# One operand of VectorE's one-hot comparisons and weighing moved to PSUM; el gathers unrolled, straight into place, 32 of 46 steps on GpSimd

### What does this kernel compute?

```python
# x (6250, 256), src and dst (100000,), dst sorted
feat = (h @ W_gat).reshape(N, 8, 32)
el = jnp.sum(feat * attn_l, axis=-1)
er = jnp.sum(feat * attn_r, axis=-1)
e = jax.nn.leaky_relu(el[src] + er[dst], 0.2)
m = jax.ops.segment_max(e, dst, num_segments=N)
e = jnp.exp(e - m[dst])
s = jax.ops.segment_sum(e, dst, num_segments=N)
a = e / s[dst]
msg = feat[src] * a[:, :, None]
out = jax.ops.segment_sum(msg, dst, num_segments=N)
...
sm = jax.nn.softmax(key, axis=1)
lam = jnp.einsum('bnd,bne->bde', sm, value)
...
x = x + shared_expert(layernorm(x)) + routed_experts(layernorm(x))
```

### Which lines change?

In `collect`, the 49 pairs of one-hot comparisons against dst take the row of 0 to 127 from a PSUM bank (f32) and not from SBUF (bf16); the comparisons for the el picks (L668, L670) are left as they were. The el gathers lose their loop, the copy of indices and the copy out of the staging tile: each of 544 indirect DMAs writes its column of `el_of_edge` itself, with one wait at the end, and 32 steps go this way (28 before), 14 by one-hot products. In `flow`, the comparison reads the row from a PSUM bank of its own, and the weighing reads the edge weights from the same bank, where one added copy per tile (128x144) puts them. The bank is taken from the result of the shared expert, which has one buffer where it had two; its first matmul now waits for the result of the tile before.

```diff
--- before.py
+++ after.py
@@ -49,7 +49,7 @@
 COLS = 17
 STEPS = STRIP // COLS
 assert STEPS * COLS == STRIP and STEPS % 2 == 0
-GATHERED = 28
+GATHERED = 32
 GJ = 2
 GE = GJ * P
 PER = 9
@@ -444,7 +444,6 @@
     st = ExitStack()
     sb = lambda *a: k.sb(st, *a)
     src = sb("src_strips", [P, STRIP], I32)
-    idx, got = sb("gather_index", [P, 2, COLS], I32), sb("gathered_el", [P, 2, COLS, H])
     dst_i, lo_i = sb("dst_int", [P, STRIP], I32), sb("dst_part", [P, STRIP], I32)
 
     lo, hi, iotab = sb("dst_lo", [P, NT * COLS], BF16), sb("dst_hi", [P, NT * COLS], BF16), sb("iota_bf16", [P, P], BF16)
@@ -466,11 +465,12 @@
     pp = [k.ps(st, f"pP{b}", [P, 512]) for b in range(2)]
     ph = k.ps(st, "pHist", [P, 512])
     px = k.ps(st, "pX", [P, 512])
-    g_land = [k.sem(f"p2_gathered{b}") for b in range(2)]
-    (ld, pad, z, kt_mm, key_done, kt_mx, nb_s, exp_done, et_done, e2_done, acc_done, oh_done, hist_mm, kept, own, own_p,
+    iotap = px[:, 0:P]
+    landed = k.sem("p2_gathered")
+    (ld, pad, z, kt_mm, key_done, kt_mx, nb_s, exp_done, et_done, e2_done, acc_done, oh_done, hist_mm, own, own_p,
      own_a, tail_pe, tail_v, idx_done, sd_s) = (
         k.sem("p2_" + n) for n in ("loaded", "padded", "zeros", "keys", "keys_again", "keys_max", "bias", "exp",
-                                   "exp_transposed", "exp_staged", "accumulated", "onehots", "histogram", "el_kept",
+                                   "exp_transposed", "exp_staged", "accumulated", "onehots", "histogram",
                                    "dve", "pool", "act", "tail_pe", "tail_dve", "index", "lam_sd"))
 
 
@@ -538,27 +538,9 @@
             load_strips(pool, src, ins["src"], idx_done)
             pool.wait_ge(idx_done, 48)
 
-            def gathers(s, b):
-                pool.tensor_copy(idx[:, b, :], src[:, ds(s * COLS, COLS)]).then_inc(own_p, 1)
-                pool.wait_ge(own_p, s + 2)
-                settle(pool, k.passed)
-                for c in range(COLS):
-                    pool.indirect_dma_start(got[:, b, c, :], None, k.el_d[:, :],
-                                            IndexOn(ap=idx[:, b, c:c + 1], axis=0)).then_inc(g_land[b], 16)
-
-            def keep(s, b, n):
-                pool.wait_ge(g_land[b], 16 * COLS * n)
-                pool.tensor_copy(k.el_e[:, ds(s * COLS, COLS), :], got[:, b, :, :]).then_inc(kept, 1)
-                pool.wait_ge(kept, s + 1)
-
-            for b in range(2):
-                gathers(b, b)
-            with pool.Fori(1, GATHERED // 2) as i:
-                for b in range(2):
-                    keep(2 * i + b - 2, b, i)
-                    gathers(2 * i + b, b)
-            for b in range(2):
-                keep(GATHERED - 2 + b, b, GATHERED // 2)
+            for c in range(GATHERED * COLS):
+                pool.indirect_dma_start(k.el_e[:, c, :], None, k.el_d[:, :], IndexOn(ap=src[:, c:c + 1], axis=0)).then_inc(landed, 16)
+            pool.wait_ge(landed, 16 * GATHERED * COLS)
 
         @block.vector
         def _(dve):
@@ -571,6 +553,7 @@
             dve.wait_ge(ld, 16 * 12)
 
             link(dve.tensor_copy(iotab[:, :], k.iota[:, :]))
+            link(dve.tensor_copy(iotap, k.iota[:, :]))
             link(dve.tensor_single_scalar(lo_i[:, :], dst_i[:, :], P - 1, ALU.bitwise_and))
             link(dve.memset(lo[:, STRIP:NT * COLS], 0.0))
             link(dve.memset(hi[:, STRIP:NT * COLS], float(PAD_DST >> 7)))
@@ -602,9 +585,9 @@
             def dst_onehots(s, b, rows, i):
 
                 dve.wait_ge(hist_mm, freed(s))
-                dve.tensor_tensor(oh_lo[:, b, :, :], iotab[:, :].unsqueeze(1).broadcast_to([P, COLS, P]),
+                dve.tensor_tensor(oh_lo[:, b, :, :], iotap.unsqueeze(1).broadcast_to([P, COLS, P]),
                                   lo[:, ds(s * COLS, COLS)].unsqueeze(2).broadcast_to([P, COLS, P]), ALU.is_equal)
-                dve.tensor_tensor(oh_hi[:, b, :, :], iotab[:, 0:NT].unsqueeze(1).broadcast_to([P, COLS, NT]),
+                dve.tensor_tensor(oh_hi[:, b, :, :], iotap[:, 0:NT].unsqueeze(1).broadcast_to([P, COLS, NT]),
                                   hi[:, ds(s * COLS, COLS)].unsqueeze(2).broadcast_to([P, COLS, NT]),
                                   ALU.is_equal).then_inc(oh_done, 1)
 
@@ -1238,10 +1221,13 @@
     pt = k.ps(st, "pT", [P, 512])
     pl = pt[:, DK * P:DK * P + X]
     ph = [k.ps(st, f"pH{j}", [P, 512]) for j in range(2)]
-    py = [k.ps(st, f"pY{b}", [P, 512]) for b in range(2)]
+    py, pv = k.ps(st, "pY", [P, 512]), k.ps(st, "pDve", [P, 512])
+    iotap = pv[:, 0:P]
+    wp = [pv[:, (b + 1) * PER * GJ * H:(b + 2) * PER * GJ * H].rearrange("p (n h) -> p n h", h=H) for b in range(2)]
     rec_in, base_in, x2n_st, late_st, y_st = ([k.sem(f"p5_{n}{b}") for b in range(2)] for n in (
         "records", "base", "x2n_stored", "late_stored", "result_stored"))
     feat_in = [k.sem(f"p5_feat{q}") for q in range(BATCH)]
+    wp_done = k.sem("p5_weights_in_psum")
     (zero, ld, tab_in, rel_s, made, ex_done, mm_done, sum_done, u_done, mv_done, sd_done, xn_done, tr_done, x2t_done, lg_mm, lg_done,
      up, gl, dn, y_s, own, own_r, own_y, x2_st) = (k.sem("p5_" + n) for n in (
         "zero", "loaded", "table", "in_tile", "weighted", "weights", "products", "sums", "x2", "mv", "sd", "x2n", "turned", "x2T",
@@ -1396,7 +1382,8 @@
             dve.sem_inc(y_s, C2)
             dve.memset(agg[:, :, :], 0.0).then_inc(zero, 1)
             dve.memset(k.logits[:, :, :], 0.0).then_inc(zero, 1)
-            dve.wait_ge(zero, 2)
+            dve.tensor_copy(iotap, k.iota[:, :]).then_inc(zero, 1)
+            dve.wait_ge(zero, 3)
             dve.wait_ge(tab_in, 48)
             dve.wait_ge(ld, 32)
             dve.wait_ge(k.shared_in, 64)
@@ -1407,17 +1394,20 @@
                 dve.tensor_tensor(rel[:, p.b, :, :], rec[:, p.b, :, :].rearrange("p g (j r) -> p g j r", j=GJ)[:, :, :, H],
                                   gt[:, ds(PER * p.t, PER)].unsqueeze(2).broadcast_to([P, PER, GJ]), ALU.subtract).then_inc(rel_s, 1)
                 dve.wait_ge(rel_s, p.t + 1)
+                dve.tensor_copy(wp[p.b], rec[:, p.b, :, :].rearrange("p g (j r) -> p (g j) r", j=GJ)[:, :, 0:H]).then_inc(wp_done, 1)
 
             def weigh(p, q):
                 n, r = 3 * p.t + q, (p.b + q) % 2
+                if q == 0:
+                    dve.wait_ge(wp_done, p.t + 1)
                 dve.wait_ge(mm_done, 3 * (n + 1))
-                dve.tensor_tensor(oh[:, r, :, :], k.iota[:, :].unsqueeze(1).broadcast_to([P, COLS_B, P]),
+                dve.tensor_tensor(oh[:, r, :, :], iotap.unsqueeze(1).broadcast_to([P, COLS_B, P]),
                                   rel[:, p.b, BATCH * q:BATCH * (q + 1), :].rearrange("p g j -> p (g j)").unsqueeze(2).broadcast_to([P, COLS_B, P]),
                                   ALU.is_equal)
                 dve.wait_ge(feat_in[q], 16 * COLS_B * (p.t + 1))
                 dve.tensor_tensor(wt[:, r, :, 0:D].rearrange("p n (h c) -> p n h c", h=H),
                                   feat[:, q, :, :].rearrange("p n (h c) -> p n h c", h=H),
-                                  rec[:, p.b, BATCH * q:BATCH * (q + 1), :].rearrange("p g (j r) -> p (g j) r", j=GJ)[:, :, 0:H].unsqueeze(3).broadcast_to([P, COLS_B, H, HD]),
+                                  wp[p.b][:, COLS_B * q:COLS_B * (q + 1), :].unsqueeze(3).broadcast_to([P, COLS_B, H, HD]),
                                   ALU.mult).then_inc(made, 1)
 
             def add(p, q):
@@ -1463,7 +1453,7 @@
 
             def result(p):
                 dve.wait_ge(dn, p.t + 1 + C2)
-                Chain(dve, own_y, p.t)(dve.tensor_tensor(yb[:, :], py[p.b][:, 0:D], k.b_down[:, X, :], ALU.add))
+                Chain(dve, own_y, p.t)(dve.tensor_tensor(yb[:, :], py[:, 0:D], k.b_down[:, X, :], ALU.add))
                 if not p.first:
                     dve.wait_ge(y_st[p.b], 16 * p.i)
                 dve.tensor_tensor(y[:, p.b, :].unsqueeze(1), yb[:, :].unsqueeze(1), agg[:, ds(p.t, 1), 0:D], ALU.add).then_inc(y_s, 1)
@@ -1538,9 +1528,9 @@
 
             def second_layer(p, c):
                 if c == 0:
-                    pe.wait_ge(y_s, p.t + 1)
+                    pe.wait_ge(y_s, p.t + C2)
                     pe.wait_ge(gl, 2 + 2 * p.t + 2)
-                last = nc.tensor.matmul(py[p.b][:, 0:D], ht[:, p.b, c * P:(c + 1) * P], k.w_down[:, X, c, :], start=c == 0, stop=c == FK - 1)
+                last = nc.tensor.matmul(py[:, 0:D], ht[:, p.b, c * P:(c + 1) * P], k.w_down[:, X, c, :], start=c == 0, stop=c == FK - 1)
                 if c == FK - 1:
                     last.then_inc(dn, 1)
 
```

### What does the profiler show before the change?

The page is one execution under the profiler, slowest core; times in us unless marked ns, Lnnn a source line. Parts: engine busy times, 40 slices in busy tenths (PEclk is TensorE's granted clock), DMA queues, the critical chain, the costliest instruction groups (busy, mean ns, idle before and its releaser), DMA issues. The chain is left out here.

```text
span 3406.6 us, 56485 instructions
## 1 busy us (share of the span) xinstructions
PE 2576.5 (76%) x14146; PEld 1999.9 (59%) x14147; DVE 1646.0 (48%) x2858; ACT 714.6 (21%) x2076; POOL 2031.6 (60%) x2068
## 2 busy tenths in 40 slices
PE   4578789996680477777777666654399999999995
PEld 3347634442450366666666544443398999999995
DVE  4559856664577466666666655654211111111111
ACT  2313212221010022222222100000132333333331
POOL 1378877777620777777777777773471444434442
PEclk8899889998685788989899777776699999999997
DMA  4200000000342554444444444456233666666565
GB/s 160 70 3 2 2 4 3 3 3 3 72 133 84 153 155 121 112 116 111 114 115 112 125 114 117 121 109 81 46 55 93 182 185 178 178 182 183 178 179 156
DMA packets 271056, 350.29 MB, mean 103 GB/s; under 512 B 129774, under 2 KB 210725, under 8 KB 270067
## 3 DMA queue, kind: packets, MB, share of 16 engines
q0 software_dynamic: 82960, 152.40, 19.7%
q1 hardware_dynamic: 153707, 172.71, 17.2%
q10 hardware_dynamic: 34328, 24.51, 2.6%
HBM read 296.50 MB, written 59.34 MB: 104 GB/s over the span
## 5 line engine op out<-in xcount | busy, mean ns | idle before, releaser
L1325 POOL DMA_INDIRECT group_feat<-feat_rows,group_records x882 | 971.2, 1101 | 426.4 <-issue 267.0
L1511 PE MATMUL pSum<-group_weighted,group_onehot 128*128 128x264 f32 x1764 | 613.6, 517 | 494.0 <-DVE node_sums L1430 384.8
L1511 PEld LDWEIGHTS pSum<-group_weighted,group_onehot 128*128 128x128 f32 x1764 | 441.4, 258 | 630.8 <-DVE node_sums L1430 288.5
L546 POOL DMA_INDIRECT gathered_el<-el_rows,gather_index x476 | 521.0, 1095 | 159.2 <-issue 136.5
L1931 PE MATMUL pY<-w_down,hiddenT 128*128 x2016 | 455.8, 379 | 0.0
L1891 ACT ACTIVATE hiddenT<-pH,b_up 128x128 f32<-128x128 f32 x1008 | 287.5, 369 | 587.1 <-PE pH L1923 587.0
L1841 DVE TENSOR_TENSOR result_plus_bias<-pY,b_down_rows 128x256 f32<-128x256 f32 x126 | 53.5, 424 | 737.6 <-PE pY L1931 731.8
L1418 DVE TENSOR_TENSOR group_weighted<-group_feat,group_records 128x1536 f32<-128x1536 f32 x147 | 258.5, 1758 | 311.1 <-DMA group_feat<-feat_rows,group_records 310.6
L1931 PEld LDWEIGHTS pY<-w_down,hiddenT 128*128 128x128 f32 x2016 | 373.5, 190 | 45.6
L1923 PE MATMUL pH<-tokensT,w_up_of_block 128*128 128x128 f32 x3360 | 394.0, 276 | 2.8 <-DMA w_up_of_block<-in_L_ffn_W1p 2.8
L1802 POOL DMA_INDIRECT sum_rows<-result,sum_index x105 | 168.5, 1605 | 367.8 <-DVE result L1851 188.0
(11 more groups left out here) (384 smaller groups left out, 3421.3 us busy)
## 6 DMA issues: line engine op xcount, KB each, us to landing
w_up_of_block<-in_L_ffn_W1p SPq DMA_DIRECT2D x105, 1024.0 KB
group_feat<-feat_rows,group_records POOLq DMA_INDIRECT x882
w_down<-in_L_ffn_W2p ACTq DMA_DIRECT2D x8, 1024.0 KB
gathered_el<-el_rows,gather_index POOLq DMA_INDIRECT x476, 2.3
group_records<-edge_rows SPq DMA_DIRECT2D x441, 10.0 KB
out<-sum_rows POOLq DMA_DIRECT2D x5, 1248.0 KB, 14.1
xn<-in_x SPq DMA_DIRECT2D x4, 1536.0 KB
feat_rows<-feat_stage SPq DMA_DIRECT2D x48, 128.0 KB
```

The lines of the kernel that those rows point to most:

```text
L546: pool.indirect_dma_start(got[:, b, c, :], None, k.el_d[:, :], IndexOn(ap=idx[:, b, c:c + 1], axis=0)).then_inc(g_land[b], 16)
L1325: pool.indirect_dma_start(feat[:, q, n, :], None, k.feat_d[:, :], IndexOn(ap=rec[:, p.b, BATCH * q + n // GJ, c:c + 1].bitcast(I32), axis= ...
L1511: last = nc.tensor.matmul(ps[u % BATCH][:, 0:GF], oh[:, r, n, :], wt[:, r, n, :], start=j == 0, stop=j == GJ - 1)
```

### How fast was the old version?

| what | value |
|---|---|
| median of three runs | 3394.0 us |
| profiled execution, its own time / its span | 3408.32 us / 3406.6 us |
| busy over the span | PE 76%, POOL 60%, DVE 48%, ACT 21% |
| el gathers (L546), 476: first and last start | 155.1 and 866.1 us |
| last copy of gathered el (L551); first work of `scan` | 868.44 and 874.8 us |
| one-hots of the histogram (L605), 49: first and last start | 227.5 and 401.3 us |
| one-hots of the el picks (L668): first start; last picked el (L685) | 438.4 and 818.4 us |
| feature gathers (L1325), 882: first and last start | 1102.3 and 2355.9 us |
| L1325 idle: "issue" / edge records, before the first | 267.0 us in 876 gaps / 159.4 us |
| L1418 waits for the features | 310.6 us in all, 115 times |
| granted clock, 1120 to 2100 us | 0.85 |

### What was expected?

GpSimd's gathers and their gaps were taken to bound flow, and GpSimd to end collect. From 3394 us, less 100 in flow and 11 in collect, with experts untouched, came 3283 us, between 3250 and 3325.

### Faster or slower?

New time over old: 0.9646, so faster.

The change takes the kernel from 3394.4 to 3276.6 us (medians of four runs each; the 3394.0 us above was the median of the first three; 3264.5 to 3289.2 us after): a ratio of 0.9646, 95% interval [0.9598, 0.9695], 118 us.

The account below looks back on a forecast made before the run.

Parts of the forecast that it names:

- Who bounds flow, and by what: Flow: GpSimd issuing 882 gathers, 971.2 us plus 267 us of gaps, together 1238 of 1254 us.
- the gap of 0.30 us per gather: Flow: the idle time between GpSimd's feature gathers, claimed to stay at 0.30 us each.
- How much of the stretch goes: Flow: gather time above 0.95 us each, 133 us in all; 100 to 110 laid to comparison and weighing, to be removed.
- the rest: Flow: the part of the 133 us of gather stretch laid to comparisons and updates that stay as they are.
- VectorE's slack: Flow: about 2.1 us a batch, shrinking by 0.7; hides added copy and single result bank, costing a little gain.
- Collect: Ends with GpSimd: 54 and about 40 us go, 68 more gathers cost 85; end near 857 us, minus 11 us.
- The way to the other side: Flow: PSUM operand read at half speed, 2.7 us more in 147 batches, kernel near 3470 us; chance of slower 0.03.

### Why was the prediction right, and what was mis-sized in it?

**The main cause.** GpSimd's indirect DMAs of feature rows set the pace of flow, and VectorE's comparison and weighing held them up. With one operand of each in PSUM the 882 gathers take 840.0 us and not 971.2, and flow from first to last gather shrinks from 1253.6 to 1134.9 us. With the flow part of the change alone the time was 0.9669 of before (112 us less), with the whole change 0.9646 (118 us less). With the weighing alone put back to two SBUF operands 104 of these came back, with the comparison alone 38.

A page of the Trainium skill states the rule. SBUF — State Buffer, section "Who interferes with whom", says that a VectorE instruction with two SBUF inputs contends with a GpSimd instruction that reads SBUF, and one with at most one SBUF input, outside the two-port modes, does not. The traces agree for gathers whose indices lie in SBUF: beside a 1.76 us weighing from SBUF alone a gather takes 1.59 us, beside the same weighing with a PSUM operand 0.94 us. The same page, in its section "SBUF: two separate sides", says that whichever instruction starts first has the shared ports for its whole length and the other is fully blocked. The first half agrees with the trace before: a gather that started 0.07 us ahead of a comparison of 2.41 us was not held. The second half does not: the comparison was not held by that gather either, and took its usual 2.41 us.

**Who bounds flow, and by what.** I forecast that gathers and their gaps fill the stage (1238 of 1254 us; the 16 us left are one wait before the last tile's first gather, so of the 159.4 us that gathers waited for edge records 142.1 and not all came before the first). Right: 840.0 + 265.3 us of 1134.9 after, and the gap of 0.30 us per gather stayed, as forecast.

**How much of the stretch goes.** I forecast 100 to 110 of 133 us for the two instructions, and that VectorE's smaller slack would eat a little: minus 100 us in flow. This term was mis-sized. 131.2 us went. In the trace before 125 us lay behind these two (98.9 and 26.0) and only 6 us behind the small updates, where 23 to 33 had been set aside for the rest. The other 6 us are within what the gathers differ by between traces of the same code (5 us). Flow became 118.7 us shorter in this pair of traces, and 112 us with the flow part alone: 12 to 19 more than forecast.

**VectorE's slack.** The forecast was that the added copy of weights (0.31 us per tile) and the single result bank hide in it. VectorE's waits for features fell from 310.6 to 195.1 us and did not vanish. GpSimd's waits between feature gathers, beyond the plain gap, rose from 16 to 27 us, and that is why 131 us less of gathers made flow only 119 us shorter. Of the 27 us, 20.7 are one wait before the last tile's first gather, where 16.0 stood before, and 6.7 one wait for edge records early in flow. With copy and single bank in place but the weighing's weights in SBUF, these waits were 14.5 us: the copy and the bank did hide, and the waits grew because the gathers run faster.

**Collect.** I forecast 54 us less in the histogram, 40 less for the copies and the waits between steps, 85 more for 68 more gathers, an end near 857 us and 11 us gained. With the histogram's row alone put back into SBUF the last gather started 55.2 us later. In the change it moved by 7.1 us: 68 more gathers cost 85 us, 56 us of stretch went (52 of it behind the histogram's comparisons), 35 us of gaps went, and the first gather started 1 us earlier. The 35 us are two terms: the 27 gaps between steps had been 46 us longer than plain ones, and the unrolled code has four gaps of 3.1 to 3.3 us, 11.5 us that were not forecast. Scan's first work came only 5.6 us earlier, half of the 11 forecast. With collect's part alone the time was 0.9988 of before, 95% interval [0.9964, 1.0012]: the 92 us that GpSimd's side gained went, but for 7, to the four steps that it took over. VectorE was done at 740 us, as forecast (735), and then stood idle to 869 us; with 28 steps on GpSimd, not 32, scan began 21.5 us earlier in its trace, but the time did not differ measurably (ratio to before 0.963 [0.9566, 0.9694]).

**The way to the other side.** That VectorE might read the broadcast PSUM operand at half the speed: it did not. The weighing took 1758 ns before and 1751 after, the comparison 956 and 952.

**The sum.** 3283 us was forecast and 3276.6 measured. Flow was set 12 to 19 us too low and collect 4 to 5 us too high, which would give 3268 to 3276 us; what is left is within the spread of the runs after (3264.5 to 3289.2 us). That the sum came within 7 us is in part luck, as the two errors have opposite signs and the runs scatter by more. The two traces differ by 140 us, of which 11.5 around scan are not shown to be the change's.

### What carries over to other kernels?

Where GpSimd issues DMAs on the critical path, look in the timeline at what VectorE runs beside a long one: if it has two inputs in SBUF, put one of them (a constant row, a small table that is copied once per tile) into PSUM. The worth can be estimated from the timeline: for every held gather, what is left of the VectorE instruction at its start, less some 0.13 us (0.95 us of a free gather less the 0.82 us that it still needs afterwards). The instructions' shares overlap, here by 20 us, so they should be counted together. What a faster engine gives should not be spent by giving it more work than its partner is relieved of: here both engines have to end a stage together, and GpSimd ended it alone by 129 us.

### What did the runs show of the hardware that was not expected?

- A held indirect DMA behaves as one that waits, not as one that runs slowly: it ends a fixed time after the VectorE instruction, however much of it was left. 268 of 268 long gathers of flow ended 0.82 us after the VectorE instruction's end, whether that lasted 0.42, 0.96 or 1.76 us, and in the histogram 44 of 44 behind 2.41 us.
- One that has started just before the VectorE instruction (0.07 us in the timeline before) is not held at all, so the loss depends on phase: 78 of 147 comparisons held a gather, 143 of 147 weighings.
- Two tensor inputs are not the only case. Five of the 268 stood behind a subtract-and-scale of one 256-wide f32 tensor from SBUF to SBUF (0.41 us), and in collect, before, single gathers were held the same way behind a cast and a bit operation on one int32 tensor. None of the gathers that started inside VectorE's 0.43 us additions with one input in PSUM was held (131 before).
- The 544 unrolled gathers stop for 3.0 to 3.3 us after every 113th, in all six traces that have the unrolled code (28 or 32 steps). What ends these gaps the traces do not show.
- The el picks are paced by TensorE (404 of 409 us busy), and a step takes longer where its granted clock over the picks is lower: 20.4 us at 1.00 (four traces), 21.0 at 0.97 (two), 21.6 at 0.93 and 23.4 at 0.84. Scan, the same code in all traces, took 214.5 us at 0.74, 220 at 0.73, 226 to 227.5 at 0.70 and 0.71, and 232 to 235 at 0.66 to 0.68.
